# Half of a layer moved from behind attention into its last octet, quad by quad

## The edit

Half 1's third layer was done in one piece behind attention. Now tiles 8 to 11 (quad 2) are normalised, turned, mixed, multiplied and added within the last octet, and tiles 12 to 15 (quad 3) alone are left behind it. The norm's statistics are taken for four tiles at a time, twice. Half 0's work within the octet moves up by two to four score blocks, PSUM banks are dealt out anew, and TensorE's order behind attention is changed. VectorE still does five steps of half 0's slots before half 1's norm and four behind it (`SLOTS_FIRST = 5`).

```diff
+        def quad_tensor(pe, g):
+            pe.wait_ge(Quad.xl_v, g + 1)
+            pe.wait_ge(Quad.xl_a, g + 1)
+            for j in range(4):
+                ins = pe.transpose(ps[:, Quad.banks[g], j * P:(j + 1) * P], xl[:, TB + 4 * g + j, :], cc("ident"))
+            ins.then_inc(Quad.tp, 1)
...
-        def norm_vector_stats(dve, vs, n, half, double, apply=True):
+        def norm_vector_stats(dve, vs, n, half, double, apply=True, tiles=(0, TB)):
...
-            lo, hi = TB * half, TB * (half + 1)
+            lo, hi = TB * half + tiles[0], TB * half + tiles[1]
...
@@ tensor_in_attention(pe, n)
-            if 236 <= n < 240:
-                ffn_tensor_v(pe, f2, 0, ((n - 236) // 2,), HALVES[n % 2])
-            if n in (248, 250):
-                raw_tensor(pe, 0, 0, lambda g: pe.wait_ge(f2.added, 2 * B + g + 1), ((n - 248) // 2,))
-            if 252 <= n < 256:
+            if 234 <= n < 238:
+                ffn_tensor_v(pe, f2, 0, ((n - 234) // 2,), HALVES[n % 2])
+            if n == 238:
                 pe.wait_ge(a.done, NO - 1)
-                moe_tensor_logits(pe, m3[0], ((n - 252) // 2,), HALVES[n % 2])
+                quad_tensor(pe, 0)
+            if n in (244, 246):
+                raw_tensor(pe, 0, 0, lambda g: pe.wait_ge(f2.added, 2 * B + g + 1), ((n - 244) // 2,))
+            if n == 245:
+                pe.wait_ge(Quad.xt, 1)
+                ffn_tensor_k(pe, f2, 1, (0,))
+            if n in (248, 249):
+                ffn_tensor_r(pe, f2, 1, (0,), HALVES[n % 2])
+            if 250 <= n < 254:
+                pe.wait_ge(Raw.xt, 2)
+                moe_tensor_logits(pe, m3[0], ((n - 250) // 2,), HALVES[n % 2])
+            if n in (254, 255):
+                ffn_tensor_v(pe, f2, 1, (0,), HALVES[n % 2])
...
         def vector_in_last_octet(dve, vs, add):
+            vs.finish(Chain(norm_vector_stats(dve, vs, Quad, 1, False, tiles=(0, 4))))
             norm_vector_xt(dve, n2, 0)
             ffn_vector_mix(dve, vs, n2, f2, 0)
             centre_experts(dve, vs)
             add()
-            ffn_vector_add(dve, vs, f2, 0)
+            ffn_vector_add(dve, vs, f2, 0, (0,))
+            quad_vector_xt(dve, 0)
+            ffn_vector_add(dve, vs, f2, 0, (1,))
+            dve.wait_ge(Quad.xt, 1)
+            ffn_vector_mix_k(vs, f2, 2)
+            ffn_vector_mix_r(f2, 2)
             vs.finish(Chain(norm_vector_stats(dve, vs, n3, 0, False)))
             vs.finish(Chain(moe_vector_gap(dve, vs, m3[0])))
+            ffn_vector_add(dve, vs, f2, 1, (0,))
...
@@ VectorE, behind attention
-            vs.finish(Chain(norm_vector_stats(dve, vs, n2, 1, False)))
-            for _ in range(4):
+            vs.finish(Chain(norm_vector_stats(dve, vs, Quad, 1, False, tiles=(4, 8))))
+            for _ in range(9 - SLOTS_FIRST):
                 vs.advance(slots)
-            norm_vector_xt(dve, n2, 1)
-            ffn_vector_mix(dve, vs, n2, f2, 1)
+            dve.wait_ge(Quad.xt, 2)
+            ffn_vector_mix_k(vs, f2, 3)
+            ffn_vector_mix_r(f2, 3)
             vs.finish(slots)
-            ffn_vector_add(dve, vs, f2, 1)
+            ffn_vector_add(dve, vs, f2, 1, (1,))
...
@@ TensorE, behind attention
-            keep_clock(pe, FILL_BANK, 12)
-            norm_tensor(pe, n2, 1)
-            keep_clock(pe, FILL_BANK, 3)
-            ffn_tensor_k(pe, f2, 1)
+            raw_tensor(pe, 1, 1, lambda g: pe.wait_ge(f2.added, 2 * B + g + 3), (0,))
+            keep_clock(pe, FILL_BANK, 8)
+            quad_tensor(pe, 1)
+            keep_clock(pe, FILL_SPARE, 2)
+            pe.wait_ge(Quad.xt, 2)
+            pe.wait_ge(Raw.xt, 2 * 1 + 1)
+            ffn_tensor_k(pe, f2, 1, (1,))
+            ffn_tensor_r(pe, f2, 1, (1,))
+            moe_tensor_logits(pe, m3[1], (0,))
+            ffn_tensor_v(pe, f2, 1, (1,))
             moe_tensor_turn_bases(pe, m3[0])
-            ffn_tensor_r(pe, f2, 1)
-            ffn_tensor_v(pe, f2, 1)
-            raw_tensor(pe, 1, 1, lambda g: pe.wait_ge(f2.added, 2 * B + g + 3), (0,))
-            keep_clock(pe, FILL_BANK, 1)
             raw_tensor(pe, 1, 1, lambda g: pe.wait_ge(f2.added, 2 * B + g + 3), (1,))
-            moe_tensor_logits(pe, m3[1])
+            moe_tensor_logits(pe, m3[1], (1,))
             moe_tensor_scales(pe, m3[0])
             keep_clock(pe, FILL_BANK, 8)
+            pe.wait_ge(m3[0].gsel, 1)
             moe_tensor_count(pe, m3[1])
```

More of the change, by code:

```diff
@@ L218, in __init__, with quad_scalar_apply, quad_vector_xt, quad_scalar_xt @@
                 self.stats, self.applied, self.turned, self.banks = stats, applied, turned, banks
+        class Quad:
+            stat = sem("quad_stats")
+            xl_v, xl_a = sem("quad_xl_by_vector"), sem("quad_xl_by_scalar")
+            tp, xt = sem("quad_turned"), sem("quad_xt_in")
+            banks = (4, 2)
+        def quad_scalar_apply(act, g):
+            act.wait_ge(Quad.stat, g + 1)
+            for t in range(TB + 4 * g + 1, TB + 4 * g + 4, 2):
+                ins = nc.scalar.activation(xl[:, t, :], x[:, t, :], ACT.Identity, bias=nmr[:, t:t + 1], scale=rstd[:, t:t + 1])
+            ins.then_inc(Quad.xl_a, 1)
+        def quad_tensor(pe, g):
[4 more added lines that the diff above has]
+            ins.then_inc(Quad.tp, 1)
+        def quad_vector_xt(dve, g):
+            dve.wait_ge(Quad.tp, g + 1)
+            nc.vector.tensor_copy(xt[:, 1, PAD + 512 * g:PAD + 512 * (g + 1)], ps[:, Quad.banks[g], :]).then_inc(Quad.xt, 1)
+        def quad_scalar_xt(act, g):
+            act.wait_ge(Quad.tp, g + 1)
+            nc.scalar.activation(xt[:, 1, PAD + 512 * g:PAD + 512 * (g + 1)], ps[:, Quad.banks[g], :], ACT.Copy).then_inc(Quad.xt, 1)
         class Raw:
@@ L241, in build @@
         STATS_DONE = 21
-        def norm_vector_stats(dve, vs, n, half, double, apply=True):
-            lo, hi = TB * half, TB * (half + 1)
+        def norm_vector_stats(dve, vs, n, half, double, apply=True, tiles=(0, TB)):
+            lo, hi = TB * half + tiles[0], TB * half + tiles[1]
+            m = hi - lo
             for t in range(lo, hi):
@@ L254, in norm_vector_stats @@
             ve, vo = stat[:, lo:hi, 2], stat[:, lo:hi, 5]
-            d, d2, v, v4 = (small[:, i, 0:TB] for i in (4, 5, 6, 7))
+            d, d2, v, v4 = (small[:, i, 0:m] for i in (4, 5, 6, 7))
             nc.vector.tensor_tensor(d, me, mo, ALU.subtract)
@@ L264, in norm_vector_stats @@
             r = rstd[:, lo:hi]
-            yield from rsqrt(vs, r, v, TB)
+            yield from rsqrt(vs, r, v, m)
             nc.vector.scalar_tensor_tensor(out=nmr[:, lo:hi], in0=mean[:, lo:hi], scalar=-1.0, in1=r,
@@ L292, in norm_tensor @@
                 ins.then_inc(n.tp, 1)
+        RAW_BANKS = ((6, 7), (3, 0), (6, 7), (6, 7))
         def raw_tensor(pe, i, b, ready, groups=(0, 1)):
@@ L299, in raw_tensor @@
                 for j in range(4):
-                    ins = pe.transpose(ps[:, 6 + g, j * P:(j + 1) * P], x[:, TB * b + 4 * g + j, :], cc("ident"))
+                    ins = pe.transpose(ps[:, RAW_BANKS[i][g], j * P:(j + 1) * P], x[:, TB * b + 4 * g + j, :], cc("ident"))
                 ins.then_inc(Raw.tp, 1)
@@ L305, in raw_scalar @@
                 act.wait_ge(Raw.tp, 2 * i + g + 1)
-                nc.scalar.activation(xt[:, b, PAD + 512 * g:PAD + 512 * (g + 1)], ps[:, 6 + g, :], ACT.Copy).then_inc(Raw.xt, 1)
+                nc.scalar.activation(xt[:, b, PAD + 512 * g:PAD + 512 * (g + 1)], ps[:, RAW_BANKS[i][g], :], ACT.Copy).then_inc(Raw.xt, 1)
         def xt_out(half, g, permuted):
@@ L345, in build, with __init__, mix @@
             done, added = sem("f_gated"), sem("f_x_added")
-            def __init__(self, before, places, k_banks, r_banks, v_banks):
-                self.before = before
+            def __init__(self, before, places, k_banks, r_banks, v_banks, by_quad=None):
+                self.before, self.by_quad = before, by_quad is not None
                 self.banks = {"k": k_banks, "r": r_banks, "v": v_banks}
                 self.mix0 = 2 * before
-                self.xd, self.xr, self.xk = ([arena_f(places[b][i], S) for b in range(B)] for i in range(3))
-                self.relu_, self.ka_, self.gate_, self.t_ = (
-                    [arena_f(places[q // 2][i] + 512 * (q % 2), 512) for q in range(2 * B)] for i in range(3, 7))
+                self.xd, self.xr, self.xk, self.relu_, self.ka_, self.gate_, self.t_ = (
+                    [arena_f(by_quad[i] if by_quad and q == 2 else places[q // 2][i] + 512 * (q % 2), 512)
+                     for q in range(2 * B)] for i in range(7))
+            def mix(self, q, gate):
+                half, g = q // 2, q % 2
+                return self.mix0 + 4 * half + (2 * g + gate if self.by_quad and half else 2 * gate + g) + 1
             def bank(self, name, q):
@@ L365, in ffn_vector_mix, with ffn_vector_mix_k, ffn_vector_mix_r @@
                     dve.wait_ge(n.xt_v, n.turned[half] + 1)
[L366 to L369, removed]
```

(54 more changed lines are left out.)

## The computation

```python
x = x + 0.5 * ffn(layernorm(x))      # token-mixing feed-forward
x = x + attention(layernorm(x))      # 8 heads, 1024 x 1024 scores
x = x + 0.5 * ffn(layernorm(x))      # "n2", "f2" below: the layer the change cuts in quads
x = x + 0.5 * moe(x)                 # 16 experts, top 2, "n3", "m3" below
x = x + linear_attention(x)
x = x + 0.5 * moe(x)                 # the same experts, "m5"

def ffn(x):                          # x_prev is x of the token before, 0 for the first
    r = sigmoid((mu_r * x + (1 - mu_r) * x_prev) @ W_r.T)
    k = (mu_k * x + (1 - mu_k) * x_prev) @ W_k.T
    return r * (square(relu(k)) @ W_v.T)

def moe(x):
    probs = softmax(x @ Wr + br); w, idx = top_k(probs, 2); w = w / w.sum()
    h = gelu(layernorm(x @ W1[e] + b1[e]))
    return sum(w * (h @ W2[e] + b2[e]) for e in idx)
```

## Baseline

| | |
|---|---|
| time, median of 3 runs | 628.17 us (623.98 to 630.31) |
| the profiled execution | 629.97 us, its span 627.8 us |
| TensorE busy | 513.6 us, 82% of the span |
| VectorE busy | 484.6 us, 77% |
| ScalarE busy | 327.2 us, 52% |
| GpSimd busy | 142.4 us, 23% |
| mean granted TensorE clock | 0.890 of full speed |

### Profiler output for the unedited kernel

The page is one execution under the profiler, slowest core; times in us unless marked ns, Lnnn a source line. Parts: engine busy times, 40 slices in busy tenths (PEclk is TensorE's granted clock), DMA queues, the critical chain, the costliest instruction groups (busy, mean ns, idle before and its releaser), DMA issues.

```text
span 627.8 us, 9476 instructions
## 1 busy us (share of the span) xinstructions
PE 513.6 (82%) x3033; PEld 272.1 (43%) x3033; DVE 484.6 (77%) x1373; ACT 327.2 (52%) x645; POOL 142.4 (23%) x188
## 2 busy tenths in 40 slices
PE   6687979989999999899485899887897886899800
PEld 3352422322223232244252777665555454777600
DVE  5997889897888998786988566797888758666722
ACT  2345536866667576798132578744232102678700
POOL 3000020000000000000075702754000073712645
PEclk8876969999999999999787799988697878799955
DMA  5005500027824000000135294421000015272432
GB/s 199 3 1 145 102 1 1 12 72 139 236 89 122 16 1 2 1 2 4 55 125 150 89 273 147 127 73 34 2 2 1 0 57 150 72 216 83 131 97 67
DMA packets 55981, 48.62 MB, mean 77 GB/s; under 512 B 5758, under 2 KB 48190, under 8 KB 55678
## 3 DMA queue, kind: packets, MB, share of 16 engines
q1 hardware_dynamic: 35326, 31.31, 18.2%
q0 software_dynamic: 4224, 8.59, 4.7%
q10 hardware_dynamic: 16384, 8.13, 4.5%
HBM read 24.94 MB, written 20.60 MB: 73 GB/s over the span
## 4 chain that ended last, share of the span: by engine, by line
PE 46%; DVE 22%; issue 10%; POOL 10%; DMA 6%; ACT 4%; SPq 2%; POOLq 0%; ACTq 0%; DVEq 0%
PE ps L747 7%; PE ps L716 7%; PE ps L737 7%; POOL rows_in L1105 5%; POOL arena L1130 4%; DVE arena L803 4%; PE ps L1193 3%; PE ps L1216 3%; PE ps L1555 2%; PE ps L1201 1%; DMA row<-in_rows 1%; PE ps L1174 1%; ACT arena L1687 1%; DVE stat L249 1%; PE ps L545 1%
## 5 line engine op out<-in xcount | busy, mean ns | idle before, releaser
L803 DVE TENSOR_REDUCE arena<-ps 128x1 f32<-128x512 f32 x256 | 162.2, 682 | 25.3 <-PE ps L716 24.9
L869 ACT ACTIVATE arena<-ps 128x512 f32<-128x512 f32 x256 | 138.3, 602 | 58.5 <-PE ps L737 57.1
L716 PE MATMUL ps<-arena 96*128 96x512 bf16 x256 | 98.4, 396 | 7.9 <-DVE arena L803 6.8
L737 PE MATMUL ps<-arena 99*128 99x512 bf16 x256 | 96.4, 388 | 3.3 <-DMA arena<-arena 2.7
L1105 POOL DMA_INDIRECT rows_in<-xl,route x64 | 62.7, 980 | 149.3 <-DVE route L1061 131.1
L1130 POOL DMA_INDIRECT arena<-rows_out,route x64 | 61.5, 960 | 79.2 <-DMA rows_out<-arena 52.5
L747 PE MATMUL ps<-arena 128*32 128x512 f32 x512 | 68.2, 605 | 0.6 <-ACT arena L869 0.4
L737 PEld LDWEIGHTS ps<-arena 99*128 99x128 bf16 x256 | 24.9, 99 | 73.8 <-ACT arena L869 48.9
L716 PEld LDWEIGHTS ps<-arena 96*128 96x128 bf16 x256 | 25.1, 99 | 51.6 <-DVE arena L803 34.2
L1280 ACT ACTIVATE arena<-ps,route 128x128 f32<-128x128 f32 x124 | 46.5, 461 | 1.4 <-PE ps L1201 1.2
L1327 DVE TENSOR_REDUCE arena<-arena 128x4 f32<-128x512 f32 (+1 forms) x32 | 21.1, 663 | 31.7 <-ACT arena L1270 31.7
(11 more groups left out here) (283 smaller groups left out, 859.4 us busy)
## 6 DMA issues: line engine op xcount, KB each, us to landing
arena<-rows_in SPq DMA_DIRECT2D x28, 256.0 KB, 4.7
rows_out<-arena ACTq DMA_DIRECT2D x28, 256.0 KB, 2.6
rows_in<-zerob SPq DMA_DIRECT2D x2, 1920.0 KB, 11.0
arena<-att_parts SPq DMA_DIRECT2D x12, 256.0 KB, 8.6
arena<-in_consts SPq DMA_DIRECT2D x2, 1024.0 KB, 5.8
arena<-zerob SPq DMA_DIRECT2D x1, 2048.0 KB, 11.7
arena<-att_parts SPq DMA_DIRECT2D x14, 128.0 KB, 8.0
att_parts<-arena SPq DMA_DIRECT2D x6, 256.0 KB
```

What stands on the lines that cost most here:

```text
L716: pe.matmul(ps[:, bank, :], a_qs[0:96, b, h, j * P:(j + 1) * P], a_ks[0:96, b, h, keys * 512:(keys + 1) * 512], start=True, stop=True).the ...
L737: pe.matmul(ps[:, score_bank(n), :], a_ks[0:99, b, h0 + h4, i * P:(i + 1) * P], a_qs[0:99, b, h0 + h4, half * 512:(half + 1) * 512], start ...
L803: nc.vector.tensor_reduce(a_nm[:, k % 2, o % 2, k // 2:k // 2 + 1], ps[:, bank, :], AX.X, ALU.max, negate=True).then_inc(a.mpu, 1)
L869: nc.scalar.activation(a_p[:, n % 16, :], ps[:, score_bank(n), :], ACT.Exp, scale=0.25).then_inc(a.ex, 1)
```

## Timing with the edit

Change in run time: +0.52%.

| | before | after |
|---|---|---|
| median of 42 runs | 630.24 us (623.98 to 635.54) | 632.3 us (628.25 to 637.07) |
| ratio | | 1.0052, 95% interval 1.0035 to 1.007 |
| the profiled execution, its span | 629.97 us, 627.8 us | 635.79 us, 633.8 us |

The change makes the kernel slower by about half a per cent: 3.3 us by the ratio, 2.1 us between the two medians. The forecast was 627.6 us, between 623.8 and 631.5, about 0.5 us under a median of 628.17 us taken from 3 runs.

A forecast was written before the change was run, and what follows sets the result against it. The prediction took VectorE, up to half 0's first send that the expert tiles wait for, as the bound. A send 1.0 us later less 1.5 us at half 1's scales gave -0.5 us: 627.6 us, range 623.8 to 631.5.

The forecast's parts named there:

- VectorE ends last, TensorE and ScalarE are still ahead of it.: Around the change: VectorE sets the time; TensorE and ScalarE get some 3 us of work; first send about 1 us later.
- The added short norm fills idle time within the octet.: Last octet: a 5.0 us norm and 4.2 us of VectorE operations are added, against 7.9 us of idle time.
- A new wait of about 1 us: Last octet: quad 2's transposes come between half 0's two additions, adding a wait of about 1 us.
- The tiles wait for half 0's rows, so the time moves with the first send.: Behind attention: TensorE's expert tiles wait for half 0's rows from GpSimd, so the first send, about 1 us later, moves the time.
- Half 1's routing is done 2 to 3 us earlier, its sends follow at once, and 1.5 us come back at the scales.: Behind attention: with one quad left, half 1's sends lose their 4.3 us gap; its scales return about 1.5 us with TensorE's order.
- the sum of +1.0 and -1.5 us: Whole kernel: first send about 1 us later, about 1.5 us back at half 1's scales, together -0.5 us.
- The prediction's own case for a slower kernel: TensorE stalls on the delayed mix, then first tiles run at the lower clock: 2 us in attention, 3 in tiles, 633 us.

## Review

### Why the prediction was wrong

**The main cause.** Two products of the half layer that was moved into the last octet (tiles 8 to 11, "quad 2") stand ahead of half 0's logits in TensorE's queue, and both wait: the key product (W_k) 0.55 us for VectorE's mix of each token with the one before, the gate product (W_r) 2.09 us for ScalarE's relu, because it writes the PSUM bank in which the key product still lies. Half 0's logits reach VectorE 4.8 us later (36.0 instead of 31.3 us after the last copy of the score-maximum ring), its first rows are sent 4.7 us later, the first expert tile is turned 4.2 us later, and 3.3 us are left at the end: ratio 1.0052 (1.0035 to 1.007). With the gate product in a bank of its own the logits came at 33.7 us and the ratio was 1.0016 (0.9987 to 1.0045). With half 0's raw turn (the transposition that feeds the logits) also put ahead of the key product, and the logits ahead of the gate product, the logits came at 32.4 us and the same work took 0.9973 (0.9942 to 1.0004) of the time before. So of the 4.8 us, 2.3 were the shared bank and 1.3 the order; the last 1.2 are VectorE's added work. These steps are read from one trace of each kernel.

**"VectorE ends last, TensorE and ScalarE are still ahead of it."** This is the step that failed. The prediction added up VectorE's work and idle time and got the first send 1 us later. VectorE's own part was sized well: with the wait for the logits gone, by the other order and the other bank, the first send was at 49.6 us against 48.6 before, 1.1 us later by the exact times. In the changed kernel VectorE was free for the logits at 32.5 us, but it then waited 3.53 us for TensorE. The 3 us of added products were counted as room that TensorE had, and not followed to where they stand in its queue. What stands in a queue ahead of the wanted result delays it by its own waits too.

**"The added short norm fills idle time within the octet."** Right. With quad 2's products out of the octet but its norm, transposition and copy in it, the logits came at 31.4 us, as before (31.3), and with the shorter norm behind attention the first rows were sent 1.4 us sooner than before.

**"A new wait of about 1 us" at the transposition of quad 2.** Right in kind: 1.68 us, and the wait for the value product ahead of it fell from 1.09 to 0.42 us.

**"The tiles wait for half 0's rows, so the time moves with the first send."** Only half true. In TensorE's queue the first tile also stands behind half 1's count (the tokens of each expert, added up) and seven fills (matmuls of zeros that keep it busy), which take 3.2 us. In the kernel before, the rows end last: TensorE stood idle for 1.03 us until they landed. In the changed kernel both end together: the rows' load is issued at 344.51 and landed some 2.9 us after its issue in the kernel before, the fills end at 347.5, and the tile is turned at 347.50. Which of the two carried the loss to the tiles is not separated by any run. With quad 2's products behind attention the rows went out 6.0 us sooner than with the change, the first tile was turned 2.0 us later, and the ratio was 1.0137.

**"Half 1's routing is done 2 to 3 us earlier, its sends follow at once, and 1.5 us come back at the scales."** This failed as well. Half 1's first send came at 80.7 us instead of 75.2, and GpSimd stood idle 5.7 us ahead of it instead of 4.3. Counted from half 0's first send, it came 27.5 us later instead of 26.7: 0.8 us more, where 2 to 3 us less were forecast. The same 27.5 us stood in the kernel with the logits ahead. From the first key matmul to the last value matmul behind attention, one quad's products (with four tiles' logits between them) took 7.2 us, where two quads' had taken 7.6: TensorE's granted clock was 0.50 between 320 and 346 us, where it had been 0.76 between 313 and 340, and quad 3's key product waited another 2.80 us for ScalarE's copy of half 1's first raw quad. VectorE waited 6.77 us for the transposed bases (where each expert's rows of half 0 begin). With the bases turned right behind the key product the wait became 1.65 us for them and 4.50 us for the value product, and the ratio was 1.0075 (1.0045 to 1.0106): their place was not the cause. The 1.5 us had no row behind it beyond the wait of 0.93 us for half 1's scales (the experts' scales, picked for its tiles), and that wait stayed at 0.93 us, since by program order TensorE makes them behind the third group's hidden product and ScalarE copies them behind the fourth group of rows, however early the routing is done.

So the sum of +1.0 and -1.5 us failed in both terms: the first became +4.7 us at the first send, and the second gave nothing back, with half 1's count 5.5 us later (76.1 instead of 70.7 us). The prediction's own case for a slower kernel named part of this (TensorE stalled on a mix, 0.55 us), but looked for most of the loss in tiles at the lower clock. In the changed kernel they had a mean of 0.90 of the full clock from 347.5 to 357 us and 1.00 from 357 to 364, where the kernel before had 0.51 for 7 us, and between the first tile and the first fetch 0.6 us of the 4.2 came back (46.3 instead of 47.0 us). Nor does the 1.2 GHz behind attention explain the ratio by itself: the kernel with the logits ahead had 0.53 between 320 and 346 us and no loss.

Part of the distance between 627.6 and 632.3 us is not the change at all: the kernel before had a median of 628.17 us in the three runs that the forecast started from and 630.24 us in 42, 2.1 us more.

On TensorE's queue, the Trainium skill (TensorE: Matmul & The Clock Gate, Architectural detail) says that it can pull weight loads ahead of matmuls in flight, while ScalarE's and VectorE's queues are strict. In this wait of the changed kernel the trace shows no weight load ahead of its matmul: the gate product's first load started at 299.34 us, its first matmul at 299.37. The trace agrees on ScalarE: its relu ran at 298.61, some 3.5 us after the key product's end, behind four other operations of its queue. TensorE's matmuls kept the program's order as well: the logits' operand was ready at 298.2 us, when ScalarE's last copy of half 0's raw turn ended, and their first matmul ran at 301.86, behind the waiting gate product.

### What to carry to other kernels

When work is moved into a stretch with idle time, follow the result that is needed first through each engine's queue, and not only the engine that was the slowest: the added operations' own waits, shared PSUM banks among them, delay all that stands behind them. Put the critical result's operations ahead of the filler in every queue. Then look for a second condition of the next stage; here half 0's rows were sent 2 to 6 us earlier than in the changed kernel in two variants, and in both half 1's count, which stands ahead of the tiles, came later and the kernel was slower.

### What the runs showed of the hardware

Behind attention the changed kernel has fewer products, and 8 and 2 fills instead of 12 and 3, and TensorE stood at 0.50 of the full clock there for 26 us. That the missing fills are the reason wasn't tried. Two key matmuls took 2.04 us there and 1.10 us in the octet.

The place where the clock falls was not the same in these traces. The first tiles had 0.51 for 7 us in the kernel before, and 1.00 in the stretches that answer to it in the changed kernel and in the one with the logits ahead. In the trace of the kernel that finishes half 0's slot numbers ahead of half 1's second norm, the octet itself had 0.77 for 21 us where the same code had 1.00 in the changed kernel. From single traces it stays open how often either happens.
